# Two gated blocks on eight cores: an earlier clear on GpSimd, regrouped warm-ups, unread products into another bank

### What does this kernel compute?

```python
x = L0_attn_y
xn = _layernorm(x, axis=-1)
s = _L0_attn_ref(xn, L0_attn_Wq, ..., L0_attn_bo)      # softmax(q k^T / 8) v Wo + bo
g = _silu(_L0_ffn_ref(xn, L0_ffn_w1, L0_ffn_b1, L0_ffn_w2, L0_ffn_b2))
x = x + s * g
xn = _layernorm(x, axis=-1)
s = _L1_attn_ref(xn, L1_attn_Wq, ..., L1_attn_bp)      # binarised projections
g = _silu(_L1_ffn_ref(xn, L1_ffn_W_fc, L1_ffn_ln_w, L1_ffn_ln_b, L1_ffn_W_proj))
x = x + s * g
return x
```

### What was edited?

GpSimd's `zero0` moves ahead of its `rstd0`. The warm-ups, eleven before `x0` (the last three of them behind the first statistics) and four behind it, become sixteen before it (the last six behind the first statistics) and the same four behind it. The unread products in front of scores go from 3, 2 and 3 (`ss3_1`, `sx2_2`, `sx3_0`) to 4, 3, 1 and 4 (`ss3_1`, `sx2_2`, `sx3_1`, `sx3_0`) and one more before `at3_1`; each group now names its bank, and waits for that bank alone instead of for all banks of the step that it stands before.

```diff
 TENSOR_ORDER = """
-warm0@ warm1@ warm2@ warm3@ warm4@ warm5@ warm6@ warm7@ warm8@ warm9@ warm10@ x0@0 warm11@ warm12@ warm13@ warm14@
+warm0@ warm1@ warm2@ warm3@ warm4@ warm5@ warm6@ warm7@ warm8@ warm9@ warm10@ warm11@ warm12@ warm13@ warm14@ warm15@
+x0@0 warm16@ warm17@ warm18@ warm19@ qk0_0@1 qk0_1@2 qk0_2@3 qk0_3@4 v0_0@5 v0_1@6 sc0_0@70 sc0_2@21 sc0_1@35 f0_1@6
...
-q3_0@1 q3_1@6 h3_1@7 sh2_1@4 pw2_0@2 k3_1@5 ss3_1@1736*3 sx2_3@2450 z2@3 ss3_0@6251 sx2_2@4073*2 pw2_3@2 w3@6 sh3_0@0
-ss3_3@1457 sx3_1@3260 pw2_2@4 ss3_2@1253 sx3_0@6740*3 ht3_0@5 ab2_0@2 ht3_1@3 sh3_1@4 pw3_1@1 sx3_3@2764 pw3_0@0
-sx3_2@5143 ab2_1@2 z3@0 at2@6 pw3_3@7 pw3_2@3 ab3_0@2 gx3@1 ab3_1@5 y2@4 at3_1@0 at3_0@7 ut2@3 y3_1@6 y3_0@1
+pw2_1@5 k3_0@4 h3_0@2 q3_0@1 q3_1@6 h3_1@7 sh2_1@4 pw2_0@2 k3_1@5 ss3_1@1736*4.1 sx2_3@2450 z2@3 ss3_0@6251
+sx2_2@4073*3.4 pw2_3@2 w3@6 sh3_0@0 ss3_3@1457 sx3_1@3260*1.3 pw2_2@4 ss3_2@1253 sx3_0@6740*4.6 ht3_0@5 ab2_0@2
+ht3_1@3 sh3_1@4 pw3_1@1 sx3_3@2764 pw3_0@0 sx3_2@5143 ab2_1@2 z3@0 at2@6 pw3_3@7 pw3_2@3 ab3_0@2 gx3@1 ab3_1@5 y2@4
+at3_1@0*1.0 at3_0@7 ut2@3 y3_1@6 y3_0@1
 """.split()
...
-rstd0 zero0 bvc0 wvl0 wll0 rstd1 wsl3 wsl2 wd0_0 wvl1 wd0_1 wd0_3 wd0_2 wd1_1 rstd2 wd1_0 tp2_1 tp2_0 st2_1 st2_0
+zero0 rstd0 bvc0 wvl0 wll0 rstd1 wsl3 wsl2 wd0_0 wvl1 wd0_1 wd0_3 wd0_2 wd1_1 rstd2 wd1_0 tp2_1 tp2_0 st2_1 st2_0
...
-LATER_WARM = {8: "stat0"}
+LATER_WARM = {10: "stat0"}
...
-    fills_of = {w.partition("@")[0]: int(w.partition("*")[2]) for w in TENSOR_ORDER if "*" in w}
+    fills_of = {w.partition("@")[0]: [int(n) for n in w.partition("*")[2].split(".")] for w in TENSOR_ORDER if "*" in w}
...
                 if name in fills_of:
-                    to = room(name)[0]
-                    for _ in range(fills_of[name]):
-                        pe.matmul(to[:, 0:P], ident[:, :], ident[:, :], start=True, stop=True)
+                    count, b = fills_of[name]
+                    before = [use for use in bank_uses[b] if tensor_names.index(use[0]) < tensor_names.index(name)]
+                    wait_for(pe, emptied_by(*before[-1]))
+                    for _ in range(count):
+                        pe.matmul(psum[:, b, 0:P], ident[:, :], ident[:, :], start=True, stop=True)
```

More of the change, by code:

```diff
@@ L41 @@
-ss3_3@1457 sx3_1@3260 pw2_2@4 ss3_2@1253 sx3_0@6740*3 ht3_0@5 ab2_0@2 ht3_1@3 sh3_1@4 pw3_1@1 sx3_3@2764 pw3_0@0
-sx3_2@5143 ab2_1@2 z3@0 at2@6 pw3_3@7 pw3_2@3 ab3_0@2 gx3@1 ab3_1@5 y2@4 at3_1@0 at3_0@7 ut2@3 y3_1@6 y3_0@1
+warm0@ warm1@ warm2@ warm3@ warm4@ warm5@ warm6@ warm7@ warm8@ warm9@ warm10@ warm11@ warm12@ warm13@ warm14@ warm15@
+x0@0 warm16@ warm17@ warm18@ warm19@ qk0_0@1 qk0_1@2 qk0_2@3 qk0_3@4 v0_0@5 v0_1@6 sc0_0@70 sc0_2@21 sc0_1@35 f0_1@6
+f0_0@7 qk0_4@4 pt0@0 qk0_6@3 pt1@7 pt2@2 pt3@5 pt4@0 sc0_3@76 sc0_4@24 x1@5 qk0_5@1 z0@0 qk0_7@3 cut0@5 v0_3@7 qk1_1@0
@@ new lines @@
+v0_2@4 pt6@1 r0_0@5 pt5@2 pt7@3 sc0_5@64 sc0_6@57 sc0_7@21 pv0_0@3 pv0_1@4 pt8@6 pt9@3 pt13@7 r0_1@5 pt12@0 qk1_2@6
+qk1_0@3 v1_2@1 qk1_3@5 r0_3@7 pt10@2 pt15@0 pt14@1 r0_2@3 pt11@4 sc1_2@26 sc1_0@17 sc1_1@34 pv0_3@0 pv0_2@1 sc1_3@52
+pt16@0 qk1_5@4 o0_0@3 qk1_4@7 o0_1@ pt17@1 pt18@5 pt20@0 ut0@4 pt21@6 sc1_4@37 sc1_5@21 r1_1@4 pt19@5 qk1_7@0 f1_1@6
+v1_3@4 f1_0@3 x2@1 qk1_6@5 v1_0@2 k2_1@6 h2_1@1 h2_0@7 q2_1@0 v1_1@3 q2_0@5 k2_0@4 r1_0@6 pt24@7 pt22@2 pt23@5 pt25@6
+sc1_6@43 sc1_7@02 pv1_0@5 pv1_1@1 ss2_1@0756 z1@2 pt26@4 r1_2@1 pt27@3 pt30@7 pt29@2 pt31@6 pt28@5 r1_3@1 ss2_0@3472
@@ new lines @@
+pv1_2@6 pv1_3@1 o1_0@5 sh2_0@3 ss2_3@4760 o1_1@ sx2_1@1234 ut1@7 sx2_0@6504 w2@7 ap0@2 ht2_1@3 ss2_2@5672 ht2_0@0 x3@1
+pw2_1@5 k3_0@4 h3_0@2 q3_0@1 q3_1@6 h3_1@7 sh2_1@4 pw2_0@2 k3_1@5 ss3_1@1736*4.1 sx2_3@2450 z2@3 ss3_0@6251
+sx2_2@4073*3.4 pw2_3@2 w3@6 sh3_0@0 ss3_3@1457 sx3_1@3260*1.3 pw2_2@4 ss3_2@1253 sx3_0@6740*4.6 ht3_0@5 ab2_0@2
+ht3_1@3 sh3_1@4 pw3_1@1 sx3_3@2764 pw3_0@0 sx3_2@5143 ab2_1@2 z3@0 at2@6 pw3_3@7 pw3_2@3 ab3_0@2 gx3@1 ab3_1@5 y2@4
+at3_1@0*1.0 at3_0@7 ut2@3 y3_1@6 y3_0@1
```

### Where does the old version spend its time?

One profiled execution on the slowest core, in us unless ns is written; L12 is line 12 of the kernel. 1 busy time (PEld: TensorE's weight loads), 2 busy tenths in 40 slices (PEclk: granted clock), 3 DMA queues, 4 the chain that ended last, 5 costly groups with the idle time before them and its releaser, 6 DMA issues.

```text
span 140.5 us, 4270 instructions; the slowest of 8 cores (137.1 to 140.5 us)
## 1 busy us (share of the span) xinstructions
PE 123.6 (88%) x1222; PEld 99.7 (71%) x1222; DVE 111.4 (79%) x254; ACT 100.9 (72%) x285; POOL 42.9 (31%) x53
## 2 busy tenths in 40 slices
PE   5446999999999999999999999899798877599981
PEld 5436989789978995889988769666665644384650
DVE  0068389999699899938999699989899998918373
ACT  2114489999999987799999997201999867576830
POOL 2064374103001300002011996660105783300040
PEclk9999999999999999999999999999999999959999
DMA  1978992000000000000000000000000000000002
GB/s 48 142 281 330 190 339 101 2 0 5 0 5 2 0 0 7 0 5 2 0 0 5 5 0 5 2 5 0 0 0 7 0 0 0 5 2 0 5 2 75
DMA packets 3190, 5.53 MB, mean 39 GB/s; under 512 B 352, under 2 KB 1504, under 8 KB 3168
## 3 DMA queue, kind: packets, MB, share of 16 engines
q1 hardware_dynamic: 2736, 4.20, 10.3%
q10 hardware_dynamic: 432, 1.07, 2.8%
HBM read 5.00 MB, written 0.26 MB: 37 GB/s over the span
## 4 chain that ended last, share of the span: by engine, by line
PE 73%; DVE 9%; issue 7%; DMA 4%; ACT 4%; DVEq 1%; POOL 1%; ACTq 0%; POOLq 0%
PE psum L525 10%; PE psum L547 10%; PE psum L514 9%; PE psum L475 6%; PE psum L600 5%; PE psum L476 5%; PE psum L477 5%; DMA x_rows<-y 4%; PE psum L690 3%; PE psum L576 3%; PE psum L677 2%; ACT probs_t L866 2%; DVE max_wide L1092 2%; PE psum L700 2%; DVE xn L1063 2%
## 5 line engine op out<-in xcount | busy, mean ns | idle before, releaser
L860 ACT ACTIVATE probs<-psum,neg_max 128x256 f32<-128x256 f32 x64 | 30.1, 507 | 2.2 <-DVE neg_max L1084 1.9
L866 ACT ACTIVATE probs_t<-psum 128x512 f32<-128x512 f32 x32 | 16.9, 609 | 14.8 <-PE psum L677 14.8
L1084 DVE TENSOR_REDUCE neg_max<-psum 128x2 f32<-128x512 f32 x32 | 20.8, 682 | 2.9 <-PE psum L514 2.8
L1092 DVE TENSOR_REDUCE max_wide<-psum 128x2 f32<-128x512 f32 x32 | 20.3, 680 | 0.1
L409 POOL TENSOR_TENSOR inv_wide<-row_inv,ones 128x256 f32<-128x256 f32 x8 | 5.0, 624 | 39.7 <-DVE row_inv L1098 35.9
L525 PE MATMUL psum<-ident,probs 128*128 128x128 f32 x128 | 16.9, 274 | 0.0
L860 ACT ACTIVATION_READ_ACCUMULATOR probs<-psum,neg_max 128x1 f32 x64 | 15.3, 239 | 0.0
L525 PEld LDWEIGHTS psum<-ident,probs 128*128 128x128 f32 x128 | 14.3, 141 | 1.4 <-issue 0.6
L547 PE MATMUL psum<-probs_t,v_rows 128*32 128x256 f32 x256 | 14.6, 380 | 0.4 <-DVE probs_t L968 0.4
L797 ACT ACTIVATE probs_t<-psum 128x512 f32<-128x512 f32 x22 | 12.8, 630 | 0.7 <-PE psum L525 0.6
L547 PEld LDWEIGHTS psum<-probs_t,v_rows 128*32 128x32 f32 x256 | 8.3, 110 | 5.4 <-issue 0.7
(11 more groups left out here) (206 smaller groups left out, 324.8 us busy)
## 6 DMA issues: line engine op xcount, KB each, us to landing
qk_rest_sb<-qk_rest SPq DMA_DIRECT2D x2, 256.0 KB, 9.0
wv_raw<-wv ACTq DMA_DIRECT2D x1, 512.0 KB, 8.3
wo_t<-wo SPq DMA_DIRECT2D x1, 512.0 KB, 10.8
wqk_xt<-wqk_t SPq DMA_DIRECT2D x1, 512.0 KB, 13.4
wqk_x<-wqk_rows SPq DMA_DIRECT2D x1, 512.0 KB, 14.1
qk_first_sb<-qk_first ACTq DMA_DIRECT2D x1, 274.0 KB, 6.3
x_rows<-y SPq DMA_DIRECT2D x2, 128.0 KB, 7.7
qk_rest_sb<-qk_rest ACTq DMA_DIRECT2D x1, 256.0 KB, 9.9
```

The costliest lines, as they stand in the source:

```text
L860: last = act.activation(probs[:, h % RP, t, :], src[:, t * TOKENS:(t + 1) * TOKENS], ACT.Exp, bias=neg_max[:, h, t:t + 1], accum_out=row_s ...
L866: act.activation(to, src, ACT.Exp).then_inc(own, 1)
L1084: dve.tensor_reduce(neg_max[:, h, :], src.rearrange("p (t k) -> p t k", t=TILES), AX.X, ALU.max, negate=True).then_inc(own, 1)
L1092: dve.tensor_reduce(max_wide[:, seq_of(i), u // 2, :, at], src.rearrange("p (t k) -> p t k", t=TILES), AX.X, ALU.max, negate=True).then_in ...
```

### How fast was the old version?

| what | before |
|---|---|
| time, median of 3 runs | 141.86 us (141.55 to 153.41) |
| the profiled execution: its time, span of its slowest core | 142.06 us, 140.5 us |
| spans of cores 0 to 7 | 137.1, 139.8, 140.5, 137.3, 140.2, 137.3, 138.0, 140.1 us |
| their mean granted clocks | 0.971, 0.962, 0.986, 0.972, 0.988, 0.973, 0.962, 0.985 |
| busy, slowest core: PE, DVE, ACT, POOL | 123.6 (88%), 111.4 (79%), 100.9 (72%), 42.9 us (31%) |
| first transpose (L492), core 2 and core 0 | starts at 11.86 and at 9.26 us |
| granted clock of core 1, 110 to 114 us and 122 to 126 us | 0.50, 0.57 |
| clear of `max_wide`, then of `v_pad`, core 2 | 0.95 us from 8.76, 1.81 us from 9.65 |
| unread products (L743), core 2 | 16 records, median 275 ns, between 108.8 and 122.8 us |

### Did it help?

The edit saved 4.7% of the run time.

The kernel after takes 134.99 us, and 135.11 us in a second execution, against 141.81 us (median of four runs) before; the ratio is 0.9529, with a 95% interval of 0.9501 to 0.9557, so it is 4.7% faster. In three more executions of the kernel after (146.92 to 147.77 us) two cores of one die ran at a granted clock of 0.82 to 0.83, and these are not compared, nor is the one of 153.41 us before.

A forecast was written before the change was run, and what follows sets the result against it. It took the slowest core's chain to bind: its held first transpose, then waits, unread products and TensorE's clock near the end. Sum: 141.9 - 1.4 - 0.9 - 0.3 - 0.5 = 138.8 us, range 137.2 to 141.0.

The forecast's parts named there:

- the term for the start: Start of the slowest core: first transpose gains about 1.4 us, not 2.2, and the shift survives to the end.
- the term for the clock near the end: TensorE, 122 to 126 us: denser work before may spare the 0.63 clock costing 1.5 us; one chance in three, 0.5 us.
- The clear held VectorE: Slowest core's start: GpSimd's clear beside VectorE's first normalisation delays the first transpose to 11.86; cleared earlier, the pair ends near 9.6.
- The warm-ups would bind the transpose: Ahead of the first transpose: twelve warm-up records take about 2.9 us from 7.48, end near 10.4, limiting the gain to 1.4 us.
- Unread products inside the waits: Near the end: unread products move into waits of 0.83 and 1.41 us; second place saves 0.9 us, first 0.3.
- The way to the other side: Near the end: five more unread products run into their scores and the clock falls a second time, 145 us; slower by over 2% 0.04.

### Why was the prediction wrong?

The forecast was 138.8 us with a range down to 137.2; the kernel took 135.0. The direction was right, and so was what the prediction said of the clear and of the unread products. What failed is the term for the start, 1.4 us where 4.0 were measured, because the warm-ups were priced at half rate and the rate of the work behind them had no term; and the term for the clock near the end, 0.5 us where 1.55 were measured. The main cause of the measured gain is this: at the start, the clear no longer holds VectorE and TensorE is at its full rate when the work begins, 4.0 us; in the tail (from the transpose of the last item to the end), unread products run inside waits and the clock no longer falls, 2.9 us. With only the clear and the warm-ups changed the ratio was 0.971, with only the unread products changed 0.978; their product, 0.950, is the measured 0.953 within the intervals.

**The clear held VectorE: right, 2.1 us.** With the clear alone moved, the first transpose starts 2.93 us behind the statistics instead of 5.01, on all eight cores. Two details were off. The prediction said that the second of the two instructions on `xn` was held for 2609 ns. That is the first; a narrower window shows both held, 2609 and 2416 ns, on the slowest core from 8.92 us over both clears to 11.6 us, while GpSimd's clears run from 8.76 to 11.46. And it said that a core whose rows land early would gain almost nothing here: the hold was the same on every core, and core 0, whose rows land early, gained the 2.1 us too. The Trainium skill ("SBUF — State Buffer", section "SBUF: two separate sides") describes a pair of ports that VectorE and GpSimd lock against each other for a whole instruction. That both instructions fell to 0.34 us once the clear was gone agrees; but here VectorE was held over two of GpSimd's instructions in a row and not over one. VectorE's statistics aren't touched: in the kernel after, those of core 0 start at 4.09 us, inside the clear, and take the usual 0.49 us.

**The warm-ups would bind the transpose: wrong on the cores that set the time.** The prediction priced the twelve warm-up records ahead of the transpose by a group of six that had taken 1.62 us, made them 2.9 us long and let the transpose gain 1.4 us and not the 2.2 that the clear alone would give. That price is TensorE's half rate. In the kernel after the twelve take 1.58 us on the one core where they run as a group of their own, and the transpose waits for `xn`; so the gain there was 2.1 us and not 1.4. Twenty records run ahead of them instead of sixteen, but that doesn't always bring the full rate: over all kernels with this order it did on six of eight such cores, and with the clear and the warm-ups alone changed one core took 2.90 us, as forecast, and its transpose waited 0.4 us for them. In the kernel after the warm-ups bind the transpose on the two cores whose rows landed first, by 0.4 and 0.6 us: they start it 3.37 and 3.54 us behind the statistics. That the price depends on the rate could be read from the kernel before: eight records behind the transpose took 1.91 us on the slow cores, while core 5 of the same execution did them in 1.09.

**No term for the rate of the real work: the largest miss.** Before, the first query and key products start 0.21 us apart on every core, for the first three of them on one core and up to 17.2 us on the slowest; after, 0.12 us apart from the second on. Together with the four shorter warm-ups behind the transpose (1.91 to 1.06 us, of which about 0.5 shows in the start of the products) that is 1.9 us of the 4.0 of the start. It takes both parts: with only the warm-ups changed three cores, the slowest ones, had the half rate behind a wait of 2.2 to 2.8 us for the held normalisation, and the ratio was 1.000; with only the clear moved the four cores with late rows kept the half rate. With both changed and the tail as before, all eight had the full rate from the second product on; the two with late rows, whose warm-ups ran slower, needed 91.8 us from the statistics to the last item's transpose, 0.5 more than the core compared here. On the slowest core of before the granted clock reads 1.00 from 12 to 18 us; the column doesn't show this half rate, the spacing of like records does. The Trainium skill says the same of the cause ("TensorE: Matmul & The Clock Gate", section "Part 1: The HAM clock gate"): the half rate is where the array starts and activity releases it. These runs agree, with 0.21 and 0.12 us for the same product.

**Unread products inside the waits: right in sum.** The sum had 0.9 + 0.3 = 1.2 us for the two places. A tail with the old products and no fall of the clock takes 36.85 us, the new one 35.6: 1.25 us. The old counts of products in the new banks give 35.5 to 35.7 us, the new counts put back behind all banks 37.9 us: the place in time decides. No run changes one of the two places alone, so how the 1.25 us splits stays open.

**The fall of the clock: right in size, wrong in its chance.** It was priced at 1.5 us, and measures 1.55 us (38.4 against 36.85 us, cores of one execution with the same program). It was given one chance in three to go, as 0.5 us. With the new products it is gone on all eight cores, and again on all eight with the old start; with the old ones in their old place it comes on eight of eight, on seven with only the clear moved, on seven with only the warm-ups changed and on four with both. What was missed is that the row ahead of the fall, 0.59 us of work in 2 us, is the wait into which four products move. In the three kernels that have products inside this wait (the kernel after, the one with only the unread products changed, the one with the old counts in the new banks) no core of 24 fell there, in one traced execution each; with the new counts behind the wait two of eight did. So it is the place that keeps the clock here, and the counts alone don't. Why some cores keep it with the wait empty is open. The slowest of eight cores sets the time, so a fall that comes on many cores is mostly paid and one that is gone everywhere is saved in full; a chance shouldn't have been averaged into the sum.

**The way to the other side**, a second fall that would have brought 145 us, didn't come about in the kernel after. It isn't empty: with the old counts in the new banks four of eight cores fell between 104 and 112 us. But it was priced too high: in the kernel before the core that fell twice has a tail of 40.4 us against 38.4, so a second fall costs 1.9 us. Over all traces an early fall came on 9 of the 40 cores with three products in front of the first scores and on none of the 24 with four. That speaks for the larger count; it isn't shown, as that count was never changed alone.

Of the 7.2 us between the spans of the two cores compared (140.5 and 133.3 us), 0.4 us is rows that landed earlier; no edit did that.

### What carries over to other kernels?

Read TensorE's rate from the spacing of like records in the stretch itself, not from the clock column alone, before taking any duration over to another place; a warm-up's price at half rate isn't its price at full rate. Fill the waits, not the moments behind them: a filler must wait for one thing that was done long ago, or it is delay (the same products behind the waits made the tail 37.9 us instead of 35.7). And put one-off clears on GpSimd where VectorE is idle anyway; beside VectorE's normalisation this one cost 2.1 us at the head of every core's chain.

### What was unexpected of the hardware?

- The granted clock of core 2 before reads 1.00 in every window from 12 to 18 us while products of 256 columns start 0.21 us apart, against 0.12 later. On core 0 the same spacing goes with a column of 0.50 at 10 to 12 us. So the column did not show this half rate on a core with no recorded change before it.
- TensorE's clock fell in stretches without a long pause. The longest idle time of TensorE ahead of the fall on core 2 is 1.41 us; it had been busy 1.55 of 2 us and then 0.59 of 2 us. A wait of 1.25 us at the same place passed without a fall on four cores when only the clear and the warm-ups were changed.
- Whether the clock falls is decided per core in one execution: with the clear and the warm-ups alone changed, four cores fell and four did not, and their tails differ by 1.55 us.
- With the start shortened, the next limit on core 7 is a transfer. The chain of waits up to 14 us goes through the second weights:

```profile
1.49 8.97 DMA qk_rest_sb<-qk_rest
...
10.54 0.64 ACT qk_high_w L800
...
11.27 0.70 DVE qk_low_w L356
...
12.22 0.36 PE psum L476
```

That core waits 1.25 us for it and reaches the last item's transpose 92.7 us behind its statistics, where core 1 needs 91.3.
